# Two chained attention layers over 32 sequences: the experts go into a period of their own, the gate projections go between attention pairs, key and query units alternate

**Profile.** How to read it: one execution, slowest core, us unless ns; L and a number is a source line. 1 busy time by engine, 2 the same in 40 slices (tenths; PEclk the granted TensorE clock), 3 DMA queues, 4 the chain that set the end, 5 groups by cost and what they waited for, 6 DMA issues and landing times. The chain is left out here.

```text
span 3851.0 us, 59362 instructions
## 1 busy us (share of the span) xinstructions
PE 2910.8 (76%) x21376; PEld 1844.2 (48%) x21376; DVE 2275.3 (59%) x6242; ACT 1767.8 (46%) x3072; POOL 929.6 (24%) x896
## 2 busy tenths in 40 slices
PE   1777887877877877877777877777877777877775
PEld 0444555444555544555544555444555544555443
DVE  5456655556655556655556665556655556665544
ACT  0344444544444544544544544544544544544543
POOL 2122212222212222212222222222222222222221
PEclk9888888888988888988888998888998888998886
DMA  2111011111011111011111011111011111011110
GB/s 94 39 35 27 18 38 35 39 38 28 18 37 35 38 38 29 18 36 34 38 38 29 21 33 39 34 38 30 18 35 37 36 38 31 18 34 39 34 36 4
DMA packets 161979, 128.40 MB, mean 33 GB/s; under 512 B 30485, under 2 KB 160921, under 8 KB 161433
## 3 DMA queue, kind: packets, MB, share of 16 engines
q1 hardware_dynamic: 161688, 124.60, 13.0%
HBM read 18.85 MB, written 4.98 MB: 6 GB/s over the span
## 5 line engine op out<-in xcount | busy, mean ns | idle before, releaser
L1384 PE MATMUL work<-w_k,xh 128*128 128x512 f16 x1024 | 341.8, 419 | 103.4 <-DVE x L1297 103.4
L1444 PE MATMUL scores<-arena 128*128 128x256 f16 (+1 forms) x1024 | 270.7, 273 | 131.0 <-DMA arena<-arena 130.9
L1096 DVE COPY o_sb<-pv 128x260 f32<-128x260 f32 x256 | 107.9, 422 | 411.2 <-PE pv L1472 411.1
L757 ACT ACTIVATE probs<-scores 128x768 f32<-128x768 f32 x256 | 207.7, 811 | 301.5 <-PE scores L1446 301.5
L1452 PE MATMUL pv<-probs,vs 128*65 128x256 f32 x1024 | 321.6, 397 | 0.0
L625 POOL TENSOR_TENSOR arena<-arena,root_qk 128x1024 f32<-128x1024 f32 x128 | 239.7, 1906 | 262.8 <-DVE root_qk L961 262.8
L1445 PE MATMUL scores<-q,k 70*128 70x256 f16 (+3 forms) x1024 | 262.3, 275 | 0.0
L671 POOL TENSOR_TENSOR xf<-x 128x256 f32<-128x256 f32 x32 | 19.6, 613 | 1003.5 <-DVE x L1204 1003.5
L716 ACT ACTIVATE tanh_a<-work 128x512 f32<-128x512 f32 x160 | 95.6, 597 | 357.1 <-PE work L1384 357.1
L760 ACT ACTIVATE probs<-scores 128x768 f32<-128x768 f32 x256 | 207.8, 812 | 95.8 <-PE scores L1546 95.6
L1086 DVE SCALAR_TENSOR_TENSOR arena<-work,w_col,arena 128x256 f16<-128x256 f32 x256 | 112.0, 479 | 236.1 <-ACT arena L746 236.0
(11 more groups left out here) (311 smaller groups left out, 7535.3 us busy)
## 6 DMA issues: line engine op xcount, KB each, us to landing
arena<-arena SPq DMA_DIRECT2D x1024, 64.0 KB, 2.0
k<-arena SPq DMA_DIRECT2D x256, 64.0 KB, 2.0
q<-arena SPq DMA_DIRECT2D x256, 64.0 KB, 2.0
x_load<-in_L_attn_x SPq DMA_DIRECT2D x32, 128.0 KB, 2.3
x_keep<-in_L_attn_x SPq DMA_DIRECT2D x32, 128.0 KB, 2.2
out<-x_keep SPq DMA_DIRECT2D x32, 128.0 KB, 1.9
arena<-in_L_attn_kconv_w SPq DMA_DIRECT2D x1, 2048.0 KB
arena<-in_L_attn_vconv_w SPq DMA_DIRECT2D x1, 2048.0 KB
```

The lines of the kernel that those rows point to most:

```text
L757: act.activation(probs[slot][:], src, ACT.Exp).then_inc(probs_ready[slot], 1)
L1384: last = pe.matmul(out_ap, lhs(a, j), rhs(b, j), start=start and n == 0, stop=n == total - 1)
L1444: pe.matmul(dst, k1[:, i, p, keys], q1[:, i, p, toks], start=True, stop=False)
```

**Starting point.**

| | before |
|---|---|
| time, median of 3 (lowest, highest) | 3850.29 us (3846.8, 3863.63) |
| the profiled execution: its own time, span of its trace | 3852.83 us, 3851.0 us |
| mean granted TensorE clock | 0.876 |
| TensorE matmul busy | 2910.8 us, 76% |
| VectorE busy | 2275.3 us, 59% |
| ScalarE busy | 1767.8 us, 46% |
| GpSimd busy | 929.6 us, 24% |

**Computes.**

```python
# layer A, on x = layernorm(input)
k = short_conv(x @ Wk); v = short_conv(x @ Wv)       # 4 taps, silu
q, k = group_rmsnorm(x @ Wq), group_rmsnorm(k)
cum = cumsum(log_sigmoid(x @ Wf + bf))
a = softmax(q k^T * scale + cum_t - cum_s, causal) @ v
out = (rmsnorm(a) * onw * silu(x @ Wg)) @ Wo
x1 = input + layernorm(out)
# layer B, on z = layernorm(x1), h = rms(z)
x2 = z + attention(rms(h wq), rms(h wk), h wv) @ wo
xf = rms(x2)
wts = top 2 of softmax(xf @ gate_w), normalized
o0 = gelu(xf e0_up) e0_down;  o1 = silu(xf w1) * (xf w2) e1_down
o2 = gelu(gelu(gelu(xf l1) l2) l3) l4;  o3 = gelu(gelu(xf e3_down) e3_up) e3_out
out = x1 + layernorm(x2 + sum wts_i * o_i)
```

**Modification.**

- Experts become a block E of their own, one period behind B; their matmuls, activations and mixing run between the next sequences' projections.
- The gate projections g00 to g11 leave the projections and stand between the first pairs of A's attention. The value unit v11 joins the other three, after A's attention.
- The turned queries have a buffer of their own, in `o_sb`; units are turned and moved in the order k0 k1 q0 q1 k2 k3 q2 q3, and the norms are computed by halves in the same order. All eight are turned inside B's attention.
- The experts' single-precision gelus go to the buffers of the probabilities.
- Both lists of banks, and the order of stages on all engines, follow. The ring positions are counted per segment; there are 35 segments in place of 34.

```diff
+WORK = ([("A", "k00"), ("A", "k01"), ("E", "e0"), ("A", "k10"), ("B", "qkv0"), ("B", "qkv1"), ("A", "k11"),
+         ("E", "e1b"), ("E", "e3b"), ("B", "kpT"), ("B", "qpT")]
+        + [("A", n) for n in ("kT0", "kT1", "qT0", "qT1", "kT2", "kT3", "qT2", "qT3")]
+        + [("B", "oB0"), ("B", "oB1"), ("B", "aT"), ("A", "g00"), ("B", "wo0"), ("B", "wo1"), ("A", "g01"),
+           ("A", "g10"), ("A", "g11"), ("X", "xT"), ("X", "gate_logits"), ("B", "xfT"), ("B", "route"), ("X", "cum"),
+           ("X", "v00"), ("X", "v01"), ("A", "yT0"), ("A", "yT1")]
+SPARE = [("A", "q00"), ("E", "e2a"), ("A", "q01"), ("B", "hT"), ("E", "e3a"), ("A", "q10"), ("E", "e2b"), ("A", "q11"),
+         ("E", "e1a"), ("E", "e2c"), ("E", "down0"), ("E", "down1"),
+         ("X", "v10"), ("X", "v11"), ("A", "yT2"), ("A", "yT3"), ("A", "attn_out")]
+BLOCKS_AHEAD = {"X": 2, "A": 1, "B": 0, "E": -1}
...
-        turned_hi, turned_lo = pair(region(3))
+        k_turned = pair(region(3))
+        q_turned = [channels(o_sb[:].rearrange("p t h d -> p t (h d)")[:, a, 0:C].bitcast(F16)) for a in range(2)]
...
-        gelu32 = [flow_b[:, 2 * i:2 * i + 2].rearrange("p a n -> p (a n)") for i in range(2)]
+        gelu32 = [pr[:].rearrange("p i t -> p (i t)")[:, 0:2 * T] for pr in probs]
...
+            def stack(seg):
+                for units in ((0, 1), (2, 3)):
+                    for u in units:
+                        stack_k(seg, u)
+                    for u in units:
+                        stack_q(seg, u)
...
-                    if name == "qT":
-
-                        act.wait_ge(k_stacked[u].sem, seg.of(k_stacked[u], 96))
...
+            run(pool, ("A", lambda s: square_k(s, 0)), ("B", square_b), ("A", lambda s: square_k(s, 1)), ("B", norm_b),
+                ("A", norm_qk), ("X", rstd_a), ("E", rstd_f), ("B", square_x2), ("A", lambda s: square_o(s, 0)),
...
+            run(act, project_q("q00"), tanh_kg_of("k00"), gelu_of("e2a", h2a), project_q("q01"), tanh_kg_of("k01"),
+                ("B", copy_hT), gelu_of("e3a", h3a), gelu_of("e0", h0), tanh_kg_of("k10"), project_q("q10"),
+                copy_qkv(0), copy_qkv(1), gelu_of("e2b", h2b), tanh_kg_of("k11"), project_q("q11"), ("E", tanh_e1),
+                gelu_of("e3b", h3b), ("E", hi_e1), gelu_of("e2c", h2c), ("B", fetch_exp), ("B", copy_pads),
...
+            run(dve, silu_kg("k00"), ("B", split_hT), gelu_lo("e2a", h2a), silu_kg("k01"), gelu_lo("e3a", h3a),
+                ("A", lambda s: sum_qk(s, 0, "q")), gelu_lo("e0", h0), silu_kg("k10"),
+                ("A", lambda s: sum_qk(s, 0, "k")), ("B", root_b), silu_kg("k11"), gelu_lo("e2b", h2b), ("B", pads),
+                ("A", lambda s: sum_qk(s, 1, "q")), ("A", lambda s: sum_qk(s, 1, "k")), ("A", root_qk),
+                ("E", swiglu), ("E", swiglu_lo), gelu_lo("e3b", h3b), gelu_lo("e2c", h2c), ("X", stats_x),
+                ("E", lambda s: mix(s, (0, 1, 2, 3))), ("E", stats_of_out),
...
+            run(pe, project_a("q00", "k00"), on_x("e2a", l1), project_a("q01", "k01"), ("B", turn_h),
+                on_x("e3a", e3d, P), on_x("e0", up0), project_a("k10", "q10"), qkv_b(0), qkv_b(1),
+                deeper("e2b", l2, "e2a", h2a), project_a("k11", "q11"), on_x("e1a", up1), on_x("e1b", up2),
+                deeper("e3b", e3u, "e3a", h3a), deeper("e2c", l3, "e2b", h2b), ("B", turn_pads), ("E", experts_down),
+                attend_b(0, 1), k_unit(0), attend_b(2), k_unit(1), attend_b(3), q_unit(0), attend_b(4), q_unit(1),
+                attend_b(5), k_unit(2, 3), attend_b(6), q_unit(2), attend_b(7), q_unit(3), attend_b(8),
+                ("B", turn_values_b), attend_a(0, 1), ("B", turn_out), project_a("g00"), attend_a(2),
+                ("B", output_b), project_a("g01"), attend_a(3), project_a("g10", "g11"), attend_a(4), ("X", turn_x),
+                ("X", gate_logits), ("B", turn_xf), attend_a(5), ("B", route), attend_a(6), attend_a(7),
+                ("X", cumulate), attend_a(8, 9), project_v(0), project_v(1), project_v(2), project_v(3),
+                y_unit(0, 1, 2, 3), ("A", output_a))
```

More of the change, by code:

```diff
@@ L39, with __init__, at @@
 SERIES = [1.0 / (2 * k + 1) for k in range(8, 0, -1)]
[L44 to L47, removed]
[4 rows of a table removed]
[L53 to L56, removed]
+WORK = ([("A", "k00"), ("A", "k01"), ("E", "e0"), ("A", "k10"), ("B", "qkv0"), ("B", "qkv1"), ("A", "k11"),
+         ("E", "e1b"), ("E", "e3b"), ("B", "kpT"), ("B", "qpT")]
+        + [("A", n) for n in ("kT0", "kT1", "qT0", "qT1", "kT2", "kT3", "qT2", "qT3")]
[3 rows of a table added]
+SPARE = [("A", "q00"), ("E", "e2a"), ("A", "q01"), ("B", "hT"), ("E", "e3a"), ("A", "q10"), ("E", "e2b"), ("A", "q11"),
+         ("E", "e1a"), ("E", "e2c"), ("E", "down0"), ("E", "down1"),
+         ("X", "v10"), ("X", "v11"), ("A", "yT2"), ("A", "yT3"), ("A", "attn_out")]
 ATTENTION = [("B", f"B{p}") for p in range(PAIRS)] + [("A", f"A{p}") for p in range(PAIRS)]
+TURNED = ["kT0", "kT1", "qT0", "qT1", "kT2", "kT3", "qT2", "qT3", "yT0", "yT1", "yT2", "yT3"]
+BLOCKS_AHEAD = {"X": 2, "A": 1, "B": 0, "E": -1}
 class Segment:
[L63 to L67, removed]
+    def __init__(self, n, offset):
+        self.n, self.offset = n, offset
     def of(self, signal, n):
-        return self.scaled(signal.per, self.offset[signal.block] * signal.per + n)
+        return self.offset[signal.block] * signal.per + n
+    def at(self, block, signal, n):
+        return self.offset[block] * signal.per + n
 class Signal:
@@ L81, with __init__, uses_before @@
 class Ring:
[L84 to L94, removed]
+    def __init__(self, size, uses, segments):
+        self.size, self.at, self.started, n = size, {}, [], 0
+        self.names = [name for _, name in uses]
+        for seg in segments:
+            self.started.append(n)
+            for block, name in uses:
+                if block in seg.offset:
+                    self.at[seg.n, name] = n
+                    n += 1
     def place(self, seg, name):
-        n = self.base[seg.name] + self.order[seg.name].index(name)
-        return n % self.size, seg.scaled(self.step, n // self.size)
+        n = self.at[seg.n, name]
+        return n % self.size, n // self.size
+    def uses_before(self, seg, slot):
+        return (self.started[seg.n] - slot + self.size - 1) // self.size
 def build(nc, x_in, w, out):
     NB = x_in.shape[0]
-    rounds = NB - 3
+    periods = range(-BLOCKS_AHEAD["X"], NB - BLOCKS_AHEAD["E"])
+    segments = [Segment(n, {block: i + ahead for block, ahead in BLOCKS_AHEAD.items() if 0 <= i + ahead < NB})
+                for n, i in enumerate(periods)]
     with ExitStack() as ctx:
@@ L281, in build @@
         q_stacked = [signal(f"q_stacked{u}", "A", 96) for u in range(4)]
-        tanh_kg = signal("tanh_kg", "A", 9)
-        tanh_v = signal("tanh_v", "X", 3)
+        tanh_kg = signal("tanh_kg", "A", 8)
+        tanh_v = signal("tanh_v", "X", 4)
         q_squared = signal("q_squared", "A", 4)
@@ L312, in build @@
         xfT_hi = signal("xfT_hi", "B", 1)
-        hid_hi = signal("hid_hi", "B", 7)
-        hid_lo = signal("hid_lo", "B", 7)
+        hid_hi = signal("hid_hi", "E", 7)
+        hid_lo = signal("hid_lo", "E", 7)
         qk_copied = signal("qk_copied", "B", TT)
@@ L338, in build @@
         wts_ready = signal("wts_ready", "B", 1)
[L339 to L348, removed]
+        tanh_b_ready = signal("tanh_b_ready", "E", 1)
+        mixed = signal("mixed", "E", TT * (NE - 1))
+        f_stats = signal("f_stats", "E", 4)
+        f_rstd = signal("f_rstd", "E", 2)
+        f_norm = signal("f_norm", "E", TT)
+        out_ready = signal("out_ready", "E", 1)
+        out_stored = signal("out_stored", "E", 16)
+        work = Ring(2, WORK, segments)
         work_filled = [sem(f"work_filled{i}") for i in range(4)]
         work_freed = [sem(f"work_freed{i}") for i in range(4)]
-        pair_ring = Ring(2, ATTENTION, rounds)
+        pair_ring = Ring(2, ATTENTION, segments)
         scores_ready = [sem(f"scores_ready{i}") for i in range(2)]
@@ L354, in build @@
         probs_used = [sem(f"probs_used{i}") for i in range(2)]
-        spare = Ring(2, SPARE, rounds)
-        spares_named = [name for _, name in SPARE]
+        spare = Ring(2, SPARE, segments)
         def place(seg, name):
-            if name in spares_named:
+            if name in spare.names:
                 slot, before_it = spare.place(seg, name)
@@ L388, in run @@
         def run(engine, *stages):
-            def play(seg):
+            for seg in segments:
                 for block, stage in stages:
@@ L395, in play @@
                         stage(seg)
[L397 to L403, removed]
         spares = [a[:].rearrange("p t h d -> p (t h d)") for a in (o_sb, vs)]
@@ L471, in batch @@
             def batch(seg, block):
-                b = seg.scaled(1, seg.offset[block])
+                b = seg.offset[block]
                 return b
@@ L502, in move_cum, with stack_unit @@
```

(131 more changed lines are left out.)

47 lines of the change are left out of this document (16 added, 31 removed), and 5 rows, old and new, of the table WORK.

**Outcome.** New time over old: 1.1063, so slower.

| | before | after |
|---|---|---|
| time, median | 3853.39 us | 4264.46 us (4259.51 to 4267.69) |
| ratio to before | | 1.1063, 95% interval 1.1034 to 1.1092 |
| the profiled execution: span of its trace | 3851.0 us | 4264.6 us |
| mean granted TensorE clock | 0.876 | 0.848 |
| matmul busy | 2910.8 us | 2906.9 us |

The account below looks back on a forecast made before the run. TensorE was taken to bound attention, a VectorE and GpSimd chain the projections, key and query moves the time between. 115.35 - 8.5 + 3.5 - 2 = 108.4 us a period, 222 less over 32, some 10 back: 3640 us, range 3490 to 3790.

Parts of the forecast that it names:

- A's stage 2 us less: From A's first scores to A's next output: experts out, gates and v11 in, a few bare drains, 2 us less a period.
- The moves' term: Between B's and A's first scores: first pair needs 18 moves instead of 30, ready before TensorE finishes B; 8.5 us less.
- B starts 3.5 us later: Before B's scores: banks of B's turned keys wait for swiglu behind root_qk; B starts at 39.3 us, not 35.8.
- The way to the other side: Chain of pads, root_qk, swiglu and last gelus stands bare; B starts 8 us later than put, giving 3896 us.
- The drains after A's last pairs: In A's stage, a few bare drains, counted within the net gain of 2 us a period.
- The term for the extra segment: Over the whole run, the one extra segment gives some 10 us back, once.

**Why the prediction was wrong.**

The change was forecast to take 115.35 us a period to 108.4, and took it to about 130. Four terms made the forecast: the moves of keys and queries no longer hold A's start back (8.5 us less), B starts later (3.5 more), A's stage, from its first scores until its output is read, gets shorter (2 less), and the extra segment costs 10 us once.

**The step that failed is "A's stage 2 us less". The main cause, not in the sum, was the store at the end of SyncE's queue.** The forecast followed the moves only as far as A's first scores, and let A's stage shrink from 49.1 to 47.1 us. It took 69.9, and that is the whole miss of the period: 22.8 us over, where the other two stages together are 1.1 us under. The experts' result is ready 15.0 us into B's stage (2049.56, after 2034.59), but its store stands behind all 48 moves, one every 0.64 us, and was issued at 2070.88, 21.3 us after the data. ScalarE waits for that store before it overwrites `x1_keep` (`x_keep` in the profile), and its very next tasks are the two small copies of which the second, `aT`, feeds TensorE: 14.2 us of idle TensorE in the midst of A's attention. In the kernel before, the same instruction waited for nothing: the store was issued at 1944.14 us and the instruction ran at 1951.56. Moving the experts a period back made it wait for a store of its own period; the diff shows this as `seg.at("B", out_stored, 0)` in place of `seg.of(out_stored, 0)`, with the store now in block E. The change also moved the instruction itself on ScalarE's list, from the projections, ahead of B's attention, to right ahead of `aT` in A's. With the store alone moved to the middle of the moves the kernel took 3951.9 us, 312.6 of the 411 us back, and A's stage fell from 69.5 to 59.0 us (means). That shows the store's place in the queue as the cause of the wait. Whether putting `aT` ahead of the waiting instruction, or giving the result a second buffer, would do as much was not run.

**Even without the store's wait, the forecast had A's stage too short.** With both faults mended (the store in the middle of the moves, and the experts' work on VectorE ahead of the root of key and query norms) it still takes 58.9 us, 11.8 more than forecast and 9.8 more than before. TensorE is busy in it for 46.7 us where it was 43.3, at a granted clock of 0.88 where it was 0.97, waits 5.5 us for copies on VectorE where it waited 0.7, and 3.4 us for moves. The exchange of experts for gates and v11 was counted as a gain of 2 us and was none. How much of the 9.8 us is work, clock and drains is not separated by a run.

**The moves' term was right in direction for the first pair.** From B's first scores to A's, 30.6 us were forecast to become 22 and became 18.3, 12.3 us less in place of 8.5; with both faults mended it is 23.0, 7.6 less. That a pair later on would wait was not in the sum: once the store no longer hid it, the fifth pair, the first that needs unit 2, waited 3.4 to 5.1 us for its moves (1500 to 2300 us, the kernel with the store moved). The 48 moves, one every 0.64 us, take about 31 us to issue; the turns shift that wait from the first pair to the fifth.

**The step "B starts 3.5 us later" was right in kind and too small.** It starts 6.2 us later (41.8 us after A's output is read, where it was 35.6; the forecast had put this at 35.8), by the means of 27 periods 7.5 us. The chain named was the right one: the root of key and query norms, then the swiglu, which alone frees the bank of the turned pads (B's padded keys and queries, which TensorE turns before their scores). The root was even done earlier than forecast: its last step starts 30.1 us after A's output is read, against 32 forecast and 38.5 before. What was left out lies behind it: the splits of the experts' hidden values into low halves run on VectorE just while GpSimd scales keys and queries, and take 2.3 us each in place of 0.68, and the down projections on TensorE stand ahead of B's scores and wait for each of them, 3.9 us a period in all (27.4 over 7). The order on VectorE is a second cause of the loss, of nearly the same size. It is not a second cause of the miss: the forecast had B's start only 2.7 us too early. With VectorE's expert work alone put ahead of the root, B's scores start 29.4 us after A's output is read in place of 41.8, 9.7 us earlier than even the forecast had them, and the changed kernel took 3976.3 us, 288 less. With that and the store's new place it took 3709.1 us, 3.8% below the kernel before: each fault by itself is enough to make the change a loss (1.026 of the time before with only the store mended, 1.032 with only VectorE's order mended), and both had to go. That this last time lies near the forecast of 3640 us is luck in part: A's stage is 11.8 us a period longer than forecast, and B starts 9.8 us earlier after A's output than forecast, for a reason that the forecast didn't have.

**The way to the other side was named, but with the wrong weight.** The forecast gave 3896 us if that chain on VectorE stood bare by 8 us more. It came 2.7 us worse than forecast, and the large loss was elsewhere. The drains after A's last pairs, put at a small part of the 2 us that A should gain, are 5.5 us a period, the longest 4.1. But with the copies that end them put first, on top of both edits, the kernel was no faster (3743.4 us against 3709.1): up to 5.5 us of waiting came in at the gated outputs, behind the root of the outputs' norms on VectorE.

**The term for the extra segment had the wrong sign.** The time ahead of B's first scores of the first sequence and the time behind those of the last one, together, were 290.2 us before (239.4 and 50.8) and 276.5 us after (229.6 and 46.8): 13.7 us less, where 10 more was forecast. So the changed kernel lost 427 us in its 31 periods, and the ends gave 14 back.

What stays open: how the slow splits (2.3 us each) and the order share the 288 us, as one edit took away both, and what makes A's stage longer than before with both faults mended.

**What to carry to other kernels.**

These are lessons from the one fault above, not rules that several kernels bear out. When a stage moves to another period, list every wait on its results, and ask for each one which period's signal it now waits for and what stands ahead of that signal in its issuing queue. A wait that was always past, as the one for the store was before, can become one on a transfer of the same period. Then follow a shared in-order queue (here 48 moves at 0.64 us) to its very end, not only to the first consumer; and look at what stands right behind a wait in an engine's list: here a copy of 0.36 us that feeds TensorE stood behind a wait of 15.9 us that it had no need of. Putting it ahead of that wait was not tried.

**What the runs showed of the hardware.**

**VectorE held up by GpSimd.** The same instruction, both inputs in SBUF, on VectorE: ahead of GpSimd's norm, and under it (the changed kernel, GpSimd's 8.38 us are four instructions).

```profile
2013.11 0.68 DVE L1280 TENSOR_TENSOR hid<-probs,hid 128x512 f16<-128x512 f32 x1
...
2025.24 2.30 DVE L1280 TENSOR_TENSOR hid<-tanh_b,hid 128x512 f16<-128x512 f32 x1 [0.77 <-ACT hid L869]
2027.46 4.69 DVE L1280 TENSOR_TENSOR hid<-probs,hid 128x512 f16<-128x512 f32 x2
```

```profile
2023.23 8.38 POOL L626 TENSOR_TENSOR arena<-arena,root_qk 128x1024 f32<-128x1024 f32 x4 [6.60 <-DVE root_qk L976]
```

Each took 2.3 us, about as long as one of GpSimd's four, and in the kernel with the splits moved ahead of the norm they took 0.68 us and GpSimd's four 7.48 us:

```profile
1899.75 0.68 DVE L1280 TENSOR_TENSOR hid<-tanh_b,hid 128x512 f16<-128x512 f32 x1
1900.35 1.28 DVE L1280 TENSOR_TENSOR hid<-probs,hid 128x512 f16<-128x512 f32 x2
...
1907.47 1.86 DVE L1312 SCALAR_TENSOR_TENSOR x<-pv,wts,x 128x96 f32<-128x96 f32 x8
```

```profile
1907.02 7.48 POOL L626 TENSOR_TENSOR arena<-arena,root_qk 128x1024 f32<-128x1024 f32 x4 [8.41 <-DVE root_qk L976]
```

The last VectorE line has one SBUF tensor and one in PSUM, and is not slowed beside the same GpSimd work: eight in 1.86 us, as the eight in the changed kernel, where GpSimd was idle (1.89). The Trainium skill, SBUF — State Buffer, section "SBUF: two separate sides", states that a VectorE instruction with two SBUF inputs and a GpSimd instruction that reads SBUF take a shared port pair in turn, each for its whole length. By that rule a split waits until the running GpSimd instruction ends, and these rows agree with it: 0.68 us alone, 2.3 under instructions of about 2 us; GpSimd's last ends at 2031.61 us and VectorE's last split at 2032.15, 0.54 us later.

**Small moves are bound by their issue.** Each of the 48 moves of 64 KB holds SyncE's queue for 0.64 us (2039.02 to 2070.24 is 31.2 us for 48 starts; one of them took 1.9 us, 1.3 more than the others), while the 16 DMA engines were busy 41% of the time from 2039.02 to 2071.47. So here the queue's issue, not the transfer, set when a late command went out.
